# Reordered evictions, an earlier head of keys, earlier bias work and clock fillers in an RWKV and cross-attention kernel on eight cores

## The chip, the cores and the metric

The kernel runs on all 8 cores of one Trainium2 chip. Each core takes 2 of the 16 sequences, 256 positions, and no core waits for another. The time is the device time of the slowest core, in microseconds.

## What is computed

Two blocks in a row, both on `x` [16, 128, 512] with `ctx` [16, 128, 512] as context. The first is an RWKV block:

```python
xa = ln(x); sx = shift(xa) - xa                       # ctx[:, 1] ahead of the first position
xxx = tanh((xa + sx * maa_x) @ maa_w1)                # 5 x 32
xk, xw, xv, xr, xg = xa + sx * (maa_stack + xxx @ maa_w2)
w = exp(-exp(time_decay + tanh(xw @ td_w1) @ td_w2))
r, k, v, g = xr @ Wr.T, xk @ Wk.T, xv @ Wv.T, silu(xg @ Wg.T)
# per head of 16, step by step over the 128 positions
a = k[:, None] * v[None, :];  out = r @ (u * a + s);  s = a + w[:, None] * s
x1 = x + (groupnorm(out) * g) @ Wo.T
x = x1 + sigmoid(xr2 @ Wfr.T) * (relu(xk2 @ Wfk.T) ** 2 @ Wfv.T)
```

The second is two layers of cross-attention with 16 heads of 128 over `ctx` (one more key and value from a bias each), then an MLP 512 to 2048 to 512 with gelu:

```python
for i in 1, 2:
    x = x + attention(ln(x) @ wq + bq, ctx @ wk + bk, ctx @ wv + bv) @ wo + bo
x = x + gelu(ln(x) @ w_fc1 + b_fc1) @ w_fc2 + b_fc2
```

## The kernel before

A core keeps `x` and all that lies between with features on the 128 partitions: 4 chunks of 128 features by 256 positions. Everything is written out by hand for each engine, in its order, with semaphores between; SyncE issues all DMAs on one queue.

**Order of the work.** Layer norm of `x`; keys and values of attention heads 0 and 1 (`early_head`, plain float32 straight from the raw weights, which needs only `ctx`); the rank-32 mixes (L956), whose products `mix_product` (L877, L880) contract over 32 rows only; the decay through `td1` (64 columns, L966) and `td2` (L970); the projections W_K, W_V, W_R (`project`, L859) and W_G (L922); the recurrence; group norm, W_O, second norm and the three feed-forward projections. Then attention: `turn(n)` is the seam with the norm before layer n (n = 2: before the MLP), `head(g)` one of 32 heads, with weights split by ScalarE (`split_high`, L269) and VectorE (`split_low`, L274) into two parts of reduced precision and three matmuls for each pair of tiles.

**The keys and values** of the 32 attention heads are made one at a time wherever TensorE has time, numbered `u`. All key products go to one PSUM bank, `K_B`, all value products to another, `V_B`. So key `u` waits for the eviction of key `u` - 1 (`k_out`, by ScalarE in `key_out`, L315), value `u` for `v_out` (L323, in attention VectorE, L319). Heads 0 and 1 are made before the mixes, `RECUR_HEADS` within the recurrence, 8 to 11 up to the second norm, 12 on in attention by `KV_TURN` (at the seams), `KEY_AT` and `VALUE_AT` (head `g` makes key `u`). A table `STEPS` is built from these, and from it a planner `split_steps` says at which head ScalarE and VectorE split which weight unit, and in which order SyncE loads them into a ring of 10. Raw weights needed early are listed in `EARLY`, in the order of their loading, with a slot each.

**The recurrence** goes over 4 chunks with 8 pairs of state rows each, 32 pairs `p`. For each pair TensorE spreads `v` over the partitions (L993, L994), VectorE multiplies by `k` (`inflow_pair`, L698), scans twice (L708) and weighs by `r` (L716), and TensorE reads the result out (L1006), four pairs later. VectorE adds `own_term` (L723) and `gn_center` (L727) when a chunk has gone through. In between TensorE issues the gate's last two columns and the products of `RECUR_HEADS`, evenly by `RECUR_PRODUCTS`. ScalarE works in steps `u` of two pairs: it sets the first column of the inflow (L631), then, at `u` = 7, 11 and 15, squares the centred chunk for the group norm (`gn_square`, L569, waiting for `gn_centered`), then empties the banks that `recur_outs(u)` names (at `u` = 11: key 5; at 12: value 5).

**Clock fillers.** `keep_clock` issues matmuls without use in a wait: at the start (L900) and at the seams of attention (L1362).

Of the kernel before, what the change touches and what calls it, by code (L numbers as in the profile page):

```python
# [13 lines left out]
def bundle(name, **fields):  # L14
# [48 lines left out]
RECUR_HEADS = range(2, 8)  # L63
KV_TURN = (([], [], [], [12], [13]), ([], [22], [], [23], [24]), ([], [], [], [], []))
KEY_AT = {2 * i: 14 + i for i in range(8)} | {H + 2 * i: 25 + i for i in range(7)}
# [3 lines left out]
EARLY = ([(("k", 0), 9, 0), (("v", 0), 9, 1)]  # L69
         + [(("r", n, half), 5 + n, half) for n in (W_K, W_V, W_R, W_G) for half in range(2)]  # L70
         + [((kind, pair), pair - 1, half) for pair in range(1, 5) for half, kind in enumerate("kv")]
# [336 lines left out]
def recurrent_programs(nc, s, psum, sb, early_sb, sem, ins):  # L408
# [123 lines left out]
    def sync(sp):  # L532
        sp.dma_start(x[:, :, :], ins.x).then_inc(x_loaded, 16)
        sp.dma_start(const[:, :, :], ins.const).then_inc(s.const_loaded, 16)
        sp.dma_start(vec[:, :, :], ins.r_vec).then_inc(vec_loaded, 16)
        sp.dma_start(small[:, :], ins.small).then_inc(small_loaded, 16)
        sp.dma_start(s.cols[:, :], ins.a_cols).then_inc(s.cols_loaded, 16)
        sp.dma_start(v_rows[0:PAIRS, :, :], ins.v_rows).then_inc(s.cols_loaded, 16)
        sp.dma_start(v_rows[s.LOW:s.VB, :, :], ins.v_rows).then_inc(s.cols_loaded, 16)
        sp.dma_start(kv_raw, ins.ctx).then_inc(s.kv_loaded, 16)  # L540
        s.load_early(sp, 0)
        s.load_early(sp, 1)
        for dst, src in ((mix1[:, :, :], ins.mix1), (mix2[:, :], ins.mix2), (mix2g[:, :], ins.mix2g),
                         (td1[:, :, :], ins.td1), (td2[:, :], ins.td2)):
            sp.dma_start(dst, src).then_inc(mix_const_loaded, 16)
        s.load_early(sp, 2)
        s.load_early(sp, 3)
        for i, room in enumerate(sel_raw):
            sp.dma_start(room[:, :, :].rearrange("p c t -> p (c t)"), ins.sel_v[i]).then_inc(sel_v_loaded[i], 16)
        for n in range(4, 10):  # L550
            s.load_early(sp, n)
        sp.dma_start(sel_r[:, :, :], ins.sel_r).then_inc(sel_loaded, 16)
        sp.dma_start(heads[:, :], ins.heads).then_inc(sel_loaded, 16)
        sp.dma_start(s.norm_vec[:, :, :, :], ins.a_vec).then_inc(s.norm_vec_loaded, 16)
        for n in range(10, len(EARLY)):
            s.load_early(sp, n)
# [4 lines left out]
    def scalar(act):  # L561
# [30 lines left out]
        round_sel(0)  # L592
        act.wait_ge(td_mm, 1)
        nc.scalar.activation(tw, BB[0][0:DD, :], ACT.Tanh).then_inc(td_tanh, 1)
        act.wait_ge(zero_ready, 1)
# [29 lines left out]
        for u in range(NU):  # L625
            c, q = divmod(u, NJ)
            if u >= 2:
                act.wait_ge(scanned, (u - 1) * 2)
            elif u:
                act.wait_ge(diag_ready, C)  # L630
            nc.scalar.activation(inflow[u % 2][:, :, :, 0], state0[:, c, q * JQ:q * JQ + JQ, :], ACT.Copy  # L631
                                 ).then_inc(first_set, 1)
            if u >= 2 * NJ - 1 and q == NJ - 1:
                gn_square(c - 1)
            if u == 0:
                act.wait_ge(proj_out, C)
                gate_out(0)
                gate_out(1)
            for kind, head in recur_outs(u):
                outs[kind](act, head)  # L640
        for kind, head in recur_outs(NU):
            outs[kind](act, head)
# [42 lines left out]
    def vector(dve):  # L685
# [44 lines left out]

        dve.wait_ge(x_loaded, 16)
# [3 lines left out]
        dve.wait_ge(s.const_loaded, 16)  # L735
        s.prepare_biases(dve, v_rows, v_diff, pair_col)
# [111 lines left out]
    def tensor(pe):  # L848
# [59 lines left out]

        def gate_product(c, some=range(C)):

            for kc in some:
                if kc == 0:
                    if c >= 2:
                        pe.wait_ge(proj_out, 4 * C + c - 1)
                    elif c == 0:
                        pe.wait_ge(mixed, len(MIXES))
                        pe.wait_ge(k_out, 2)
                    else:
                        pe.wait_ge(v_out, 2)
                unit, off = ("r", W_G, kc // 2), (kc % 2) * PIECE + c * P  # L920
                s.wait_early(pe, unit)
                mm = nc.tensor.matmul(GATE_B[c % 2], s.early(unit)[:, off:off + P], inputs[W_G][:, kc, :], start=kc == 0,  # L922
                                      stop=kc == C - 1)
# [28 lines left out]
        for done, dst, cols in ((0, BB[0], slice(0, P)), (1, BB[1][0:DM, :], slice(P, 5 * DM))):  # L952
# [4 lines left out]
            mm.then_inc(rank_mm, 1)  # L957
        pe.wait_ge(rank_tanh, 2)
        mix_product(0)
        for n, f in enumerate(MIXES):  # L960
            if n + 1 < len(MIXES):
                mix_product(n + 1)
            if f == MIX_W:
                pe.wait_ge(mixed, 1)
                for c in range(C):
                    mm = nc.tensor.matmul(BB[0][0:DD, :], td1[:, c, :], m[n % 2][:, c, :], start=c == 0, stop=c == C - 1)  # L966
                mm.then_inc(td_mm, 1)
                pe.wait_ge(td_tanh, 1)
# [78 lines left out]
        pe.wait_ge(fr_gate, C)  # L1047
        pe.wait_ge(x2_ready, C)
# [4 lines left out]
def attention_programs(nc, s, psum, sb, sem, out):  # L1053
# [229 lines left out]
    def tensor(pe):  # L1283
# [80 lines left out]
        def turn(n):  # L1364
            behind_probs, behind_context, behind_output, behind_mean, behind_var = KV_TURN[n]
            if n:
                turn_probs(n * H - 1)
                output(n * H - 2)
                make_keys(behind_probs)
                context(n * H - 1)  # L1370
                make_keys(behind_context)
                output(n * H - 1)
# [203 lines left out]
```

## Time and profile before

| | |
|---|---|
| three timed runs | 504.45, 531.16, 540.45 us (median 531.16) |
| the profiled execution | 488.11 us |
| its span, slowest core (7) | 486.3 us |
| spans of the eight cores | 479.1 to 486.3 us |
| mean granted TensorE clock | 0.964 (core 7) to 0.985 |
| busy: TensorE, VectorE, ScalarE | 453.1 (93%), 302.8 (62%), 218.3 us (45%) |
| DMA | 56.26 MB, mean 116 GB/s |
| matmul of 256 columns, mean | 280 to 298 ns in attention and MLP |

The profile is of one execution on its slowest core, and all times within it are counted from that core's first instruction. On core 7 the stages lie so: norm and first heads up to 22 us, mixes and decay to 41, projections to 74, recurrence to 158, the rest of the RWKV block to 209, attention layers to 318 and 424, MLP to 486. The granted clock is a share of 2.4 GHz; 0.50 is 1.2 GHz.

### The profile page before, as it was taken

To read this page: it belongs to the slowest core of one execution; us is meant where nothing else is said; L and a number is where in the kernel's file an instruction comes from. 1 tells how busy PE (TensorE), PEld (TensorE's weight loads), DVE (VectorE), ACT (ScalarE), POOL (GpSimd) and SP (SyncE) were. 2 spreads that over 40 slices of the span, in tenths; PEclk is the share of its full clock that TensorE was granted. 3 is DMA by queue.
4 is the path that set the end of the run, shared out by engine and by line. 5 is a ranking of instruction groups with operands and counts; after the bars stand their busy time and mean duration, and the time that the engine had idled before them with its cause. 6 is when DMAs were issued, how large, how long until landed. Compare 5 with 4: busy or idle time off the path is not lost.

```text
span 486.3 us, 7664 instructions; the slowest of 8 cores (479.1 to 486.3 us)
## 1 busy us (share of the span) xinstructions
PE 453.1 (93%) x2932; PEld 408.6 (84%) x2932; DVE 302.8 (62%) x589; ACT 218.3 (45%) x521; POOL 0.3 (0%) x5
## 2 busy tenths in 40 slices
PE   7999999989798999988999999898999999699996
PEld 6757888868686788877999999787999999578996
DVE  3642258999798648265676575576765754465553
ACT  3413331010112526336666576637665764357661
POOL 0000000000000000000000000000000000000000
PEclk9877999999799999998999999999999999799999
DMA  8999542010101020232445363531353635303401
GB/s 219 324 321 340 161 165 86 1 43 2 43 1 43 1 87 1 88 133 84 129 134 173 96 208 97 167 129 44 131 173 94 210 92 172 98 32 128 132 1 44
DMA packets 16355, 56.26 MB, mean 116 GB/s; under 512 B 2112, under 2 KB 2496, under 8 KB 16192
## 3 DMA queue, kind: packets, MB, share of 16 engines
q1 hardware_dynamic: 16320, 55.78, 35.7%
q8 instruction: 24, 0.39, 0.4%
q14 instruction: 11, 0.09, 0.1%
HBM read 55.25 MB, written 0.52 MB: 115 GB/s over the span
## 4 chain that ended last, share of the span: by engine, by line
PE 72%; DVE 17%; ACT 4%; issue 4%; DMA 2%; SPq 1%; DVEq 0%; ACTq 0%
PE psum L1345 14%; PE psum L1291 12%; PE psum L859 10%; PE psum L341 5%; PE psum L355 5%; DVE r_m L708 3%; PE psum L1308 3%; DVE r_inflow L698 3%; PE psum L369 3%; DVE r_sx L708 3%; PE psum L1327 3%; PE psum L385 3%; PE psum L877 2%; DMA whole<-in_weights 2%; PE psum L1317 1%
## 5 line engine op out<-in xcount | busy, mean ns | idle before, releaser
L274 DVE TENSOR_TENSOR w_lo<-raw,w_hi 128x1024 fp32r<-128x1024 f32 x68 | 81.5, 1217 | 8.3 <-ACT w_hi L269 8.2
L269 ACT ACTIVATE w_hi<-raw 128x1024 fp32r<-128x1024 f32 x68 | 69.7, 1055 | 3.1 <-DMA raw<-in_weights 3.1
L1345 PE MATMUL psum<-a_c_hi,w_hi 128*128 128x256 f32 x192 | 57.3, 298 | 2.7 <-DVE a_c_lo L282 1.4
L1291 PE MATMUL psum<-a_h_hi,w_hi 128*128 128x256 f32 x192 | 55.0, 287 | 3.5 <-DVE a_h_lo L278 3.0
L1345 PE MATMUL psum<-a_c_hi,w_lo 128*128 128x256 f32 x192 | 54.8, 285 | 0.0
L1345 PE MATMUL psum<-a_c_lo,w_hi 128*128 128x256 f32 x192 | 54.7, 285 | 0.0
L1291 PE MATMUL psum<-a_h_hi,w_lo 128*128 128x256 f32 x192 | 53.8, 280 | 0.0
L1291 PE MATMUL psum<-a_h_lo,w_hi 128*128 128x256 f32 x192 | 53.7, 280 | 0.0
L1121 ACT ACTIVATE a_prob<-psum,a_neg_max 128x128 f32<-128x128 f32 x64 | 23.1, 365 | 53.4 <-DVE a_neg_max L1200 53.4
L1291 PEld LDWEIGHTS psum<-a_h_hi,w_hi 128*128 128x128 f32 x192 | 36.2, 189 | 6.1 <-issue 3.2
L1345 PEld LDWEIGHTS psum<-a_c_hi,w_hi 128*128 128x128 f32 x192 | 37.1, 193 | 3.9 <-issue 3.9
L1345 PEld LDWEIGHTS psum<-a_c_lo,w_hi 128*128 128x128 f32 x192 | 37.1, 193 | 0.0
L1345 PEld LDWEIGHTS psum<-a_c_hi,w_lo 128*128 128x128 f32 x192 | 36.9, 192 | 0.0
L1291 PEld LDWEIGHTS psum<-a_h_lo,w_hi 128*128 128x128 f32 x192 | 36.2, 189 | 0.0
L1291 PEld LDWEIGHTS psum<-a_h_hi,w_lo 128*128 128x128 f32 x192 | 36.1, 188 | 0.0
L369 PE MATMUL psum<-r_ctx,whole 128*128 128x256 f32 x96 | 26.3, 402 | 5.4 <-ACT k L315 3.4
L1196 DVE TENSOR_REDUCE a_row_max<-psum 128x2 f32<-128x256 f32 x32 | 13.5, 421 | 21.6 <-PE psum L1308 21.6
L631 ACT ACTIVATE r_inflow<-r_small 128x8 f32<-128x8 f32 x16 | 3.4, 215 | 51.8 <-DVE r_m L708 30.6
L762 DVE SCALAR_TENSOR_TENSOR r_m<-psum,r_vec,r_sx 128x256 f32<-128x256 f32 x20 | 8.6, 479 | 28.5 <-PE psum L877 22.3
L385 PE MATMUL psum<-raw,r_ctx 128*128 128x256 f32 x96 | 25.5, 394 | 0.0
L341 PE MATMUL psum<-kv_hi,w_hi 128*128 128x256 f32 x80 | 25.0, 313 | 0.0
L698 DVE TENSOR_TENSOR r_inflow<-r_k_t,psum 128x508 f32<-128x508 f32 x32 | 21.6, 676 | 5.4 <-PE psum L994 3.8
(183 smaller groups left out, 1046.1 us busy)
## 6 DMA issues: line engine op xcount, KB each, us to landing
raw<-in_weights SPq DMA_DIRECT2D x82, 512.0 KB, 3.6
whole<-in_weights SPq DMA_DIRECT2D x14, 512.0 KB, 15.0
r_sel_r<-in_sel_r SPq DMA_DIRECT2D x1, 1024.0 KB, 19.8
x<-in_x SPq DMA_DIRECT2D x1, 512.0 KB, 3.7
r_ctx<-in_ctx SPq DMA_DIRECT2D x1, 512.0 KB, 7.1
r_gate<-in_sel_v SPq DMA_DIRECT2D x1, 512.0 KB, 11.9
r_k_t<-in_sel_v SPq DMA_DIRECT2D x1, 512.0 KB, 13.2
out<-x SPq DMA_DIRECT2D x2, 256.0 KB, 2.1
```

Source lines behind the costliest of these rows:

```text
L269: nc.scalar.activation(w_high[n % RING][:, :], raw[n % RING][:, :], ACT.Copy).then_inc(w_hi, 1)
L274: nc.vector.tensor_tensor(w_low[n % RING][:, :], raw[n % RING][:, :], w_high[n % RING][:, :].bitcast(F32), ALU.subtract).then_inc(w_lo, 1)
L341: mm = nc.tensor.matmul(K_B, wp[a][:, off + c * P:off + c * P + P], kv[b][:, c, :], start=c == 0 and i == 0, stop=c == C - 1 and i == len( ...
L355: mm = nc.tensor.matmul(V_B, kv[b][:, c, s * L:s * L + L], wp[a][:, c * 2 * K:c * 2 * K + 2 * K], start=False, stop=c == C - 1 and i == le ...
L369: mm = nc.tensor.matmul(K_B, early(unit)[:, off:off + P], ctx[:, c, :], start=c == 0, stop=c == C - 1)
L385: mm = nc.tensor.matmul(V_B, ctx[:, c, s * L:s * L + L], early(unit)[:, c * 2 * K:c * 2 * K + 2 * K], start=False, stop=c == C - 1)
L698: nc.vector.tensor_tensor(pair_of(inflow, p)[:, :, :, 1:L], seqs(k_t, c)[:, :, 0:L - 1].unsqueeze(1).broadcast_to([P, 2, GB, L - 1]), SPRE ...
L708: scan = nc.vector.tensor_tensor_scan(pair_of(states, p)[:, j, :], decay[:, p // PC, :, :].rearrange("p b t -> p (b t)"), pair_of(inflow, ...
L859: mm = nc.tensor.matmul(banks[c], s.early(unit)[:, off:off + P], inputs[n][:, kc, :], start=kc == 0, stop=kc == C - 1)
L1121: nc.scalar.activation(prob[b2][:, b, :], S_B[:, b * L:b * L + L], ACT.Exp, scale=SCALE, bias=neg_max[b2][:, b:b + 1], accum_out=row_sum[b ...
L1291: mm = nc.tensor.matmul(dst, wp[a][:, off + c * P:off + c * P + P], src[b][:, c, :], start=c == 0 and i == 0, stop=c == C - 1 and i == len ...
L1345: mm = nc.tensor.matmul(out_bank(c), wp[a][:, PIECE + c * P:PIECE + c * P + P], src[b][:, :], start=False, stop=last and c % 2 == 1 and i ...
```

## The change

- `gn_square` is placed behind the evictions of `recur_outs` in ScalarE's step.
- Head 2 leaves the recurrence. Its key and value are made in four parts of two chunks each among the mixes: a part of the key before the wait for the tanh of the rank products, one behind the first mix product, a part of the value before the decay's first product and one before the wait for its tanh. ScalarE empties both banks there, and `round_sel(0)` moves behind them. `EARLY` loads key pair 1 ahead of W_K and value pair 1 behind it.
- The loads of `v_rows`, `const` and `cols` are issued ahead of `x`, and `prepare_biases` stands ahead of the centring on VectorE.
- In the second attention layer the keys 25 to 31 are made one head later each, and so the values.
- Fillers: four float32 products before the wait for `x2_ready` at the end of the RWKV block, and twice 8 fillers in the turn before the MLP.

```diff
-RECUR_HEADS = range(2, 8)
+RECUR_HEADS = range(3, 8)
-KEY_AT = {2 * i: 14 + i for i in range(8)} | {H + 2 * i: 25 + i for i in range(7)}
+KEY_AT = {2 * i: 14 + i for i in range(8)} | {H + 1 + 2 * i: 25 + i for i in range(7)}
-EARLY = ([(("k", 0), 9, 0), (("v", 0), 9, 1)]
-         + [(("r", n, half), 5 + n, half) for n in (W_K, W_V, W_R, W_G) for half in range(2)]
-         + [((kind, pair), pair - 1, half) for pair in range(1, 5) for half, kind in enumerate("kv")]
+EARLY = ([(("k", 0), 9, 0), (("v", 0), 9, 1), (("k", 1), 0, 0)] + [(("r", W_K, half), 5, half) for half in range(2)]
+         + [(("v", 1), 0, 1)] + [(("r", n, half), 5 + n, half) for n in (W_V, W_R, W_G) for half in range(2)]
+         + [((kind, pair), pair - 1, half) for pair in range(2, 5) for half, kind in enumerate("kv")]
...
     def sync(sp):
+        sp.dma_start(v_rows[0:PAIRS, :, :], ins.v_rows).then_inc(s.cols_loaded, 16)
+        sp.dma_start(v_rows[s.LOW:s.VB, :, :], ins.v_rows).then_inc(s.cols_loaded, 16)
+        sp.dma_start(const[:, :, :], ins.const).then_inc(s.const_loaded, 16)
+        sp.dma_start(s.cols[:, :], ins.a_cols).then_inc(s.cols_loaded, 16)
         sp.dma_start(x[:, :, :], ins.x).then_inc(x_loaded, 16)
-        sp.dma_start(const[:, :, :], ins.const).then_inc(s.const_loaded, 16)
...
-        s.load_early(sp, 2)
-        s.load_early(sp, 3)
+        for n in range(2, 6):
+            s.load_early(sp, n)
...
         nc.scalar.activation(th_g, BB[1][0:DM, :], ACT.Tanh).then_inc(rank_tanh, 1)
-        round_sel(0)
+        s.key_out(act, 2)
         act.wait_ge(td_mm, 1)
         nc.scalar.activation(tw, BB[0][0:DD, :], ACT.Tanh).then_inc(td_tanh, 1)
+        s.early_value_out(act, 2)
+        round_sel(0)
...
-            if u >= 2 * NJ - 1 and q == NJ - 1:
-                gn_square(c - 1)
             if u == 0:
...
             for kind, head in recur_outs(u):
                 outs[kind](act, head)
+            if u >= 2 * NJ - 1 and q == NJ - 1:
+                gn_square(c - 1)
...
+        dve.wait_ge(s.const_loaded, 16)
+        s.prepare_biases(dve, v_rows, v_diff, pair_col)
         dve.wait_ge(x_loaded, 16)
         dve.wait_ge(t_mean, 1)
...
-        dve.wait_ge(s.const_loaded, 16)
-        s.prepare_biases(dve, v_rows, v_diff, pair_col)
...
+        def head_part(product, head, half):
+            for c in (2 * half, 2 * half + 1):
+                product(pe, head, ctx, c)
...
-                        pe.wait_ge(k_out, 2)
+                        pe.wait_ge(k_out, 3)
                     else:
-                        pe.wait_ge(v_out, 2)
+                        pe.wait_ge(v_out, 3)
...
+        head_part(s.early_key, 2, 0)
         pe.wait_ge(rank_tanh, 2)
         mix_product(0)
+        head_part(s.early_key, 2, 1)
         for n, f in enumerate(MIXES):
             if n + 1 < len(MIXES):
                 mix_product(n + 1)
             if f == MIX_W:
+                head_part(s.early_value, 2, 0)
                 pe.wait_ge(mixed, 1)
...
                 mm.then_inc(td_mm, 1)
+                head_part(s.early_value, 2, 1)
                 pe.wait_ge(td_tanh, 1)
...
         pe.wait_ge(fr_gate, C)
+        for _ in range(4):
+            nc.tensor.matmul(s.K_B, ones_e, ctx[:, 0, :], start=True, stop=True)
         pe.wait_ge(x2_ready, C)
...
                 make_keys(behind_probs)
+                if n == ATT:
+                    keep_clock(8)
                 context(n * H - 1)
                 make_keys(behind_context)
+                if n == ATT:
+                    keep_clock(8)
                 output(n * H - 1)
```

## Rows read from the trace of the kernel before

**Rows 1.** The page, chain that ended last: its shares of the span by engine.

```profile
PE 72%; DVE 17%; ACT 4%; issue 4%; DMA 2%; SPq 1%; DVEq 0%; ACTq 0%
```

**Rows 2.** Windows, core 7: stretch, length, busy us, granted clock, DMA share, GB/s.

```profile
14.00:18.00 4.00, 4.00 (x13) 3.27 (x12) 3.70 (x8) 2.44 (x5) 0.00 (x0) 0.57 1.03 312
22.00:28.00 6.00, 5.54 (x25) 3.53 (x23) 0.63 (x2) 3.37 (x5) 0.00 (x0) 1.00 1.01 339
28.00:36.00 8.00, 7.43 (x18) 4.29 (x18) 5.32 (x9) 0.48 (x2) 0.00 (x0) 0.57 1.00 322
...
38.00:46.00 8.00, 8.00 (x22) 5.97 (x22) 2.98 (x5) 2.92 (x6) 0.00 (x0) 0.57 1.00 334
```

**Rows 3.** Windows of core 3, mix stage.

```profile
38.00:42.00 4.00, 4.00 (x12) 2.90 (x11) 2.53 (x5) 1.47 (x3) 0.00 (x0) 0.58 0.97 319
```

**Rows 4.** Chain in order of time, mixes and projections: start us, us, what.

```profile
22.18 3.58 PE psum L956 x16
...
41.01 9.22 PE psum L859 x32
...
52.15 7.10 PE psum L859 x32
```

**Rows 5.** Timeline of the recurrence, step 11: start us, us, instruction, idle before it.

```profile
127.69 0.42 ACT L569 ACTIVATE r_k_t<-r_og 128x256 f32<-128x256 f32 x1 [5.41 <-DVE r_og L727]
128.02 0.46 ACT L315 ACTIVATE k<-psum,k_bias 128x256 f32<-128x256 f32 x1
...
128.62 2.04 PE L369 MATMUL psum<-r_ctx,whole 128*128 128x256 f32 x4 [3.44 <-ACT k L315]
...
133.33 0.68 DVE L698 TENSOR_TENSOR r_inflow<-r_k_t,psum 128x508 f32<-128x508 f32 x1 [3.31 <-PE psum L994]
```

**Rows 6.** Waits of VectorE, cores 7 and 5: total us, times, longest.

```profile
DVE r_inflow L698 <- PE psum L994: 3.8, 3, 3.3
...
DVE r_inflow L698 <- PE psum L994: 1.3, 2, 1.1
```

**Rows 7.** Timeline of the front, VectorE and TensorE.

```profile
8.24 1.41 DVE L734 TENSOR_TENSOR r_inflow<-x,psum 128x256 f32<-128x256 f32 x4 [7.11 <-PE psum L868]
...
13.09 2.40 PE L369 MATMUL psum<-r_ctx,whole 128*128 128x256 f32 x8 [1.93 <-DMA whole<-in_weights]
...
13.28 1.74 DVE L739 RECIPROCAL r_r_t<-r_r_t 128x256 f32<-128x256 f32 x1
...
18.34 1.67 DVE L691 SCALAR_TENSOR_TENSOR r_inflow<-r_sx,r_vec,r_xa 128x256 f32<-128x256 f32 x4
```

**Rows 8.** The page, DMA issues: size and median us from issue to landing.

```profile
whole<-in_weights SPq DMA_DIRECT2D x14, 512.0 KB, 15.0
...
x<-in_x SPq DMA_DIRECT2D x1, 512.0 KB, 3.7
```

**Rows 9.** Chain in order of time: start of the second layer, last turn.

```profile
332.01 0.71 PE psum L1308 x4
...
337.01 0.71 PE psum L1308 x4
...
338.29 1.43 PE psum L355 x12
...
418.93 0.87 PE psum L1327 x4
...
420.96 2.91 PE psum L1345 x12
```

**Rows 10.** Timeline, ScalarE at head 16 and TensorE at the last two heads.

```profile
334.58 2.01 ACT L269 ACTIVATE w_hi<-raw 128x1024 fp32r<-128x1024 f32 x2
...
411.01 0.44 PE L1317 MATMUL psum<-const,a_prob 128*128 128x128 f32 x2 [0.66 <-DVE a_prob L1211]
...
416.12 0.44 PE L1317 MATMUL psum<-const,a_prob 128*128 128x128 f32 x2 [2.07 <-DVE a_prob L1211]
```

**Rows 11.** Waits of TensorE, 160 to 236 us.

```profile
PE psum L1377 <- DVE x L845: 2.2, 1, 2.2
```

More of the change, by code:

```diff
@@ L532, in sync @@
     def sync(sp):
+        sp.dma_start(v_rows[0:PAIRS, :, :], ins.v_rows).then_inc(s.cols_loaded, 16)
+        sp.dma_start(v_rows[s.LOW:s.VB, :, :], ins.v_rows).then_inc(s.cols_loaded, 16)
+        sp.dma_start(const[:, :, :], ins.const).then_inc(s.const_loaded, 16)
+        sp.dma_start(s.cols[:, :], ins.a_cols).then_inc(s.cols_loaded, 16)
         sp.dma_start(x[:, :, :], ins.x).then_inc(x_loaded, 16)
-        sp.dma_start(const[:, :, :], ins.const).then_inc(s.const_loaded, 16)
         sp.dma_start(vec[:, :, :], ins.r_vec).then_inc(vec_loaded, 16)
         sp.dma_start(small[:, :], ins.small).then_inc(small_loaded, 16)
-        sp.dma_start(s.cols[:, :], ins.a_cols).then_inc(s.cols_loaded, 16)
-        sp.dma_start(v_rows[0:PAIRS, :, :], ins.v_rows).then_inc(s.cols_loaded, 16)
-        sp.dma_start(v_rows[s.LOW:s.VB, :, :], ins.v_rows).then_inc(s.cols_loaded, 16)
         sp.dma_start(kv_raw, ins.ctx).then_inc(s.kv_loaded, 16)
@@ L545, in sync @@
             sp.dma_start(dst, src).then_inc(mix_const_loaded, 16)
-        s.load_early(sp, 2)
-        s.load_early(sp, 3)
+        for n in range(2, 6):
+            s.load_early(sp, n)
         for i, room in enumerate(sel_raw):
             sp.dma_start(room[:, :, :].rearrange("p c t -> p (c t)"), ins.sel_v[i]).then_inc(sel_v_loaded[i], 16)
-        for n in range(4, 10):
+        for n in range(6, 12):
             s.load_early(sp, n)
@@ L554, in sync @@
         sp.dma_start(s.norm_vec[:, :, :, :], ins.a_vec).then_inc(s.norm_vec_loaded, 16)
-        for n in range(10, len(EARLY)):
+        for n in range(12, len(EARLY)):
             s.load_early(sp, n)
```

## The prediction

> **What bounds the kernel now.** The chain on the page is read first: 72% of the span stands on TensorE and 17% on VectorE [rows 1], and the VectorE part is nearly all one stretch, the recurrence, from 74 to 152 us. So a microsecond taken from another engine counts only where TensorE or the recurrence's VectorE waits for it. The windows of the mix stage come second [rows 2]: from 22 to 46 us TensorE is busy nearly all the time, and yet in two stretches of 8 us its granted clock is 0.57, between the levels of 1.2 and 2.4 GHz and mostly at the lower. The timeline of the recurrence is third [rows 5]: there one stall stands out. The front, the seam into the second attention layer and the turn before the MLP are read last [rows 7 to 11].
>
> **Recurrence: squares behind evictions, and one head less.** At `u` = 11 ScalarE starts its square at 127.69 only because VectorE's centring ended then; the eviction of a key bank, queued behind it, runs at 128.02, and TensorE, which has waited for that bank 3.44 us, begins at 128.62. VectorE gets its next product at 133.33, after 3.31 us idle [rows 5]. Over the whole stage VectorE waits 3.8 us in 3 waits for these products on core 7 and 1.3 us on core 5 [rows 6]. The edit puts `recur_outs` first. What now stands behind the square is only the next `first_set`, and `gn_variance` in TensorE's queue, four pairs later. Head 2's eight products also leave the stage: 48 instead of 56 products over 32 pairs, so by the arithmetic of `RECUR_PRODUCTS` no bank emptied at `u` = 11 is needed before pair 24. Either edit alone removes the 3.3 us. The 0.3 us waits follow the same stall and should go too; I leave the short one at the start. Term: -3.6 us on core 7. Bounds: -1.1 (a core that stalls like core 5) and -3.8. Taking head 2's TensorE work out brings nothing more, as VectorE sets the pace there.
>
> **Mix stage: head 2 comes in.** Head 2 is 16 matmul records of key and value and two of bias. W_V's projection, at the full clock, is 32 records in 7.10 us, 0.22 each [rows 4]; so 18 cost at most 4.0 and, the bias ones being cheaper, I take 3.7 us. TensorE's idle time in 22 to 36 us is (6.00 - 5.54) + (8.00 - 7.43) = 1.0 us [rows 2], in the waits where the four parts are put. So 2.7 us lie on the path at the full clock. At that clock the waits for VectorE and ScalarE would be longer than the trace shows, since these don't speed up; from the order of the work I put what could be hidden at 2.0, so 1.7 is the lower bound of the cost.
>
> Against it stands the clock. Work lost to it is 0.43 x 8 + 0.43 x 8 = 6.9 us [rows 2]. W_K's projection shows it: 9.22 us against 7.10 for the same 32 records [rows 4]. The head's parts fill the waits around the 32-row mix products and the 64-column decay product with 128 x 128 work. If the clock held at 2.4 GHz throughout, the stage would gain 6.9 - 1.7 to 2.7 = 4.2 to 5.2 us. If nothing changes in the clock, the value half (8 records, 0.22 each) costs double, and the stage loses 3.7 + 1.8 - 1.0 = 4.5 us. Between these I take a case that a core of this run shows: core 3 still has 4 us at 0.58 in 38 to 42 us [rows 3], a loss of 1.7. Term: 2.7 - 6.9 + 1.7 = -2.5 us; bounds -5.2 and +4.5.
>
> What the row shows and a page of the Trainium skill can be weighed here. The rows have TensorE idle for 0.57 us in all in 28 to 36 us, at a clock of 0.57 [rows 2]. The Trainium skill, TensorE: Matmul & The Clock Gate, section "Loop structure matters more than you think", says that VectorE's copies out of PSUM between matmuls leave the engine warm and that long DMA waits cool it. By that, there is no wait here worth filling, and the stage would come out at the +4.5 above. The trace disagrees in so far as the clock fell with neither a DMA wait nor a long gap.
>
> The parts bring TensorE new waits, for two loads and for `k_out` and `v_out` of head 1; all mix products are queued behind them, so what came late there would count in full. `("k", 1)` is now the third weight load, issued right behind the mix constants by 9 us, `("v", 1)` the sixth, some 2 us on; with the page's median of 15.0 us to landing [rows 8] that is 24 and 26 us, for uses at about 26 and 31. W_K to W_G come one or two places later, 512 KB each at 322 GB/s [rows 2], so up to 3.3 us; TensorE waited for no weight after its first head, and I put it at nothing. ScalarE's rounding of the first selection moves behind the decay's tanh and is 1 us that comes before the four exponentials; W_K's first product waits for these, and TensorE has the third mix's eight products in between. Nothing, within 0.3 us.
>
> **Front: biases and x.** The issue of x moves from first to fifth, past two small ones, the constants and the columns: four issues of about 0.47 us, 1.9 us later; x landed 3.7 us after its issue [rows 8]. VectorE's bias block, from the centring's end at 9.65 to the reciprocal at 13.28, then lies ahead of the centring, which began at 8.24 [rows 7], and in exchange the reciprocal no longer waits for it. From centring to reciprocal needs about 3.6 us (11.8 would have been possible), so a centring at up to 9.7 loses nothing. Behind it, TensorE's first head waits for its weights until 13.09, whatever x does, and `mix_x` was ready at 20.0 when TensorE came for it at 22.0 to 22.2: 2.0 us of cover [rows 4, 7]. Were the block to begin only at 8.2, the centring would come at 11.9 and the reciprocal 2.2 us later: 0.2 us past the cover. TensorE's waits here shift, and 4 us at 0.57 follow [rows 2]: that may go (-1.7) or come again. Term: 0; bounds -1.7 and +1.9.
>
> **Second layer: the keys one head later.** `KEY_AT` moves keys 25 to 31 from heads 16, 18, ... to 17, 19, ... At head 16 the key product (about 1.4 us) goes, and only one unit instead of two is split there. The score of head 17 had to wait for ScalarE's query, behind 2.01 us of splitting from 334.58 [rows 9, 10]. Now one unit is split, so the splitting ends some 1.0 us sooner, and 0.2 sooner again as ScalarE no longer empties the key: the score begins at 335.8 instead of 337.01, -1.2. At the end a value product of 1.55 us (12 records of 1.43 and the bias) falls into head 30, where TensorE was idle 0.66 us [rows 9, 10]: +0.9, less 0.5 for output and transposes that then follow without a gap. Term: -0.8; bounds -1.7 and +0.3.
>
> **Fillers.** The four before `x2_ready` are eight records of 0.22, 1.8 us, in a wait of 2.2 us [rows 11]: nothing; without that cover they would cost 1.8. The two groups of eight in the last turn are different. One record costs 0.12 at the full clock (12 in 1.43) and 0.24 at the lower (12 in 2.91) [rows 9]. The first group stands between `output(30)` and `context(31)`; the wait of 2.07 us lies before it [rows 10], and its context begins at 418.93 with ScalarE's copy done: it is on the path, 0.95 at the full clock, 1.9 at the lower. The second fits the wait of about 1.2 us for `c_lo`. The clock could be back for the last product, 2.91 down to 1.43, which leaves 0.4. Term +0.9; bounds +0.4 and +1.9.
>
> **Sum.** -3.6 - 2.5 + 0 - 0.8 + 0.9 = -6.0. The profiled execution is 488.11 us, so 482.1, a ratio of 0.988. The three runs are 504.45 to 540.45, all longer than the profiled one; their median is 531.16, and 0.988 of it is **524.6 us**.
>
> **Rivals.**
> A. The clock in the mixes is as before and the head only costs: 4.5 - 3.6 - 0.8 + 0.9 = +1.0, 489.1 profiled, 532.2 on the median. The rule of the Trainium skill above would have it so. It speaks for it that TensorE was busy 93% of 28 to 36 us already; against it, that dense stretches (46 us on) never lose the clock. Slower than before from a stage cost of 3.5 us on. Chance 0.23.
> B. The clock comes back entirely, in the front too: -5.2 - 3.6 - 1.7 - 0.8 + 0.4 = -10.9, 477.2, or 519.3. For it: no core keeps its clock in the mixes, so all have this to gain. Chance 0.17.
> C. The stall in the recurrence doesn't go but moves, as to another bank: -2.5 - 0.8 + 0.9 = -2.4, 485.7, or 528.5. Against it: the order of ready times above. Chance 0.10.
> The forecast has 0.50.
>
> **Range and chances.** Its own range is 522 to 528 on the median. The runs of one kernel lie 504 to 540 apart, and 0.988 of these is 498 to 534; with the profiled level of 477 to 489 below it, 480 to 537 holds all but the ends. About 2% is what a measurement of this kernel can tell from no change. Only B is faster than that (-2.2%), and the forecast where other cores' clocks add to it: 0.23. Slower by over 2% (over +10 us) needs A and a clock lost anew: 0.08. Within: 0.69.
>
> **What would show it.** In the recurrence no VectorE wait for a spread over 0.5 us, and its stage shorter by 3 to 4 us. In the mixes the granted clock of 28 to 46 us, and W_K in 7.1 us rather than 9.2, with recurrence beginning 2 to 3 us earlier. The reciprocal by 13.3. Head 17's score, 5.0 us behind head 16's [rows 9], comes 3.8 us behind it. In the last turn `context(31)` some 1 us later behind `output(30)`. I am wrong if x lands so late that the first mixes wait for VectorE, or if the clock drops in the recurrence with its thinner filling.

## The result, and the profile after

In six executions of the changed kernel the median is 482.74 us (482.07 to 501.20). The kernel before, run beside it, has a median of 503.63 (six executions, 486.82 to 540.45, the three shown above among them). The ratio of comparable executions is **0.9896 [0.9866, 0.9926]**: about 1% faster, less than the 2% that count as a difference. (In many executions of either kernel two or more cores are disturbed: their mean granted clock is about 0.92 or less, in the profiled ones because they run at 0.81 for 100 us and more, and they take 10 us or more longer; such cores are left out of every comparison here.)

The profiled execution took 482.88 us. Its page:

```profile
span 481.1 us, 7711 instructions; the slowest of 8 cores (478.3 to 481.1 us)
PE 453.3 (94%) x2956; PEld 406.7 (85%) x2956; DVE 302.6 (63%) x589; ACT 217.9 (45%) x521; POOL 0.3 (0%) x5
...
PE 70%; DVE 19%; ACT 5%; issue 4%; DMA 1%; SPq 0%; DVEq 0%; ACTq 0%
...
whole<-in_weights SPq DMA_DIRECT2D x14, 512.0 KB, 13.1
...
x<-in_x SPq DMA_DIRECT2D x1, 512.0 KB, 5.8
```

Nothing in the shares tells of the change [rows 1]; `x` alone stands out, 5.8 us from issue to landing instead of 3.7 [rows 8]. The stages say more. They are cut where a core starts the rank products, where VectorE starts its first and ends its last `inflow_pair`, at the group norm's spread over the heads, and at each seam; each number is the median of the eight cores in one profiled execution.

| stage, us | before | after | |
|---|---|---|---|
| start to rank products | 20.6 | 22.2 | +1.6 |
| mixes, decay, projections | 51.3 | 48.6 | -2.7 |
| recurrence on VectorE | 76.9 | 73.1 | -3.8 |
| tail of the recurrence | 14.2 | 15.7 | +1.5 |
| rest of the RWKV block | 44.5 | 44.4 | -0.1 |
| first attention layer | 107.9 | 108.4 | +0.5 |
| second attention layer | 105.3 | 105.7 | +0.4 |
| MLP | 57.4 | 57.8 | +0.4 |

The medians of the last output product are 478.0 and 475.5, those of the slowest core 481.8 and 476.6.

**The mixes.** Windows of core 0 after (stretch, length, busy us of PE, PEld, DVE, ACT and POOL with instructions, granted clock, DMA share, GB/s), the last two behind the recurrence:

```profile
28.00:36.00 8.00, 8.00 (x35) 5.08 (x33) 5.91 (x10) 0.85 (x2) 0.00 (x0) 1.00 1.01 339
38.00:46.00 8.00, 8.00 (x37) 6.76 (x38) 2.89 (x5) 3.85 (x9) 0.00 (x0) 1.00 0.97 319
144.00:148.00 4.00, 1.98 (x8) 1.07 (x7) 4.00 (x7) 2.58 (x4) 0.00 (x0) 1.00 0.15 58
148.00:152.00 4.00, 3.83 (x9) 2.08 (x10) 0.72 (x2) 0.00 (x0) 0.00 (x0) 0.57 0.00 0
```

The clock is 1.00 where core 7 before had 0.57 [rows 2]. Six of the eight cores hold it from 20 us to the recurrence; cores 3 and 7 fall once, at 37 and 40 us. Before, no core held it. The chain of core 0 shows the price, the four parts of head 2 all on it, and W_K at the full clock:

```profile
25.99 1.06 PE psum L369 x4
27.05 1.92 PE psum L879 x8
28.97 1.06 PE psum L369 x4
...
32.27 0.87 PE psum L385 x4
...
35.01 1.06 PE psum L385 x4
...
39.91 7.11 PE psum L861 x32
```

**The recurrence.** VectorE's only wait for a spread on core 7, 74 to 152 us, and the timeline of the step where it stood still 3.31 us before [rows 5, 6]:

```profile
DVE r_inflow L700 <- PE psum L1004: 0.2, 1, 0.2
```

```profile
126.60 0.42 ACT L569 ACTIVATE r_k_t<-r_og 128x256 f32<-128x256 f32 x1 [5.15 <-DVE r_og L729]
126.92 0.20 ACT L633 ACTIVATE r_inflow<-r_small 128x8 f32<-128x8 f32 x1
127.02 0.46 ACT L315 ACTIVATE k<-psum,k_bias 128x256 f32<-128x256 f32 x1
...
127.79 1.02 PE L385 MATMUL psum<-raw,r_ctx 128*128 128x256 f32 x4
```

The square still stands right ahead of a key's eviction, but it is one of the next step, and TensorE has a value product to do meanwhile. The stage is 73.1 us on every core, from 74.3 (core 5) to 77.2 (core 6) before.

The stall before had two parts. Windows of core 7, then of core 5, in the kernel before:

```profile
126.00:134.00 8.00, 5.38 (x15) 4.51 (x16) 4.69 (x10) 1.15 (x4) 0.00 (x0) 0.57 0.08 34
126.00:134.00 8.00, 4.57 (x26) 4.14 (x26) 6.85 (x13) 1.22 (x5) 0.00 (x0) 1.00 0.13 53
```

On all eight cores TensorE waits 3.4 us for the key bank. On core 5 the granted clock stays at 1.00 and VectorE stands still for 1.1 us. On the seven others the clock falls to its lower level around the end of this wait, and VectorE stands still for 2.1 to 3.3 us. After, and in experiment 5 below, neither the wait nor the fall is there; in experiments 6 and 7, where the squares still stand first, 1.7 us of the wait is left, without a fall and at no cost to VectorE.

**The front.** Core 0, timeline of the first layer norm after:

```profile
2.57 0.43 SPq L537 DMA_DIRECT2D x<-in_x  x1
...
8.28 3.54 PE L870 MATMUL psum<-x,const 128*128 128x256 f32 x8 [2.32 <-DMA x<-in_x]
...
11.94 1.42 DVE L738 TENSOR_TENSOR r_inflow<-x,psum 128x256 f32<-128x256 f32 x4 [1.91 <-PE psum L870]
...
15.60 1.75 DVE L741 RECIPROCAL r_r_t<-r_r_t 128x256 f32<-128x256 f32 x1 [2.25 <-ACT r_r_t L576]
```

`x` lands at about 8.3 and the mean product, under way by 6.9 us on every core before, starts there; on five of the eight cores it takes 3.1 to 3.8 us instead of 2.0, as the clock has fallen (8 to 12 us of core 0: 0.57). The centring comes at 11.9 and the reciprocal at 15.6, against 8.24 and 13.28 on core 7 before [rows 7].

### The profile page after: what moved, and what is told of

It is laid out like the page before. It is cut to its first block, busy times and chain, and to the rows that moved or that the text cites. A ratio compares the mean times of both kernels' runs of the same rounds, so it can differ in the third digit from the quotient of the medians.

```text
span 481.1 us, 7711 instructions; the slowest of 8 cores (478.3 to 481.1 us)
## 1 busy us (share of the span) xinstructions
PE 453.3 (94%) x2956; PEld 406.7 (85%) x2956; DVE 302.6 (63%) x589; ACT 217.9 (45%) x521; POOL 0.3 (0%) x5
## 4 chain that ended last, share of the span: by engine, by line
PE 70%; DVE 19%; ACT 5%; issue 4%; DMA 1%; SPq 0%; DVEq 0%; ACTq 0%
PE psum L1357 14%; PE psum L1303 13%; PE psum L861 10%; PE psum L355 5%; PE psum L341 5%; DVE r_sx L710 4%; DVE r_m L710 4%; DVE r_inflow L700 4%; PE psum L1320 3%; PE psum L1339 3%; PE psum L385 2%; PE psum L369 2%; PE psum L879 2%; PE psum L870 1%; PE psum L1329 1%
## 5 line engine op out<-in xcount | busy, mean ns | idle before, releaser
L1208 DVE TENSOR_REDUCE a_row_max<-psum 128x2 f32<-128x256 f32 x32 | 13.5, 422 | 21.4 <-PE psum L1320 21.4
L369 PE MATMUL psum<-r_ctx,whole 128*128 128x256 f32 x96 | 24.7, 381 | 0.0
L1218 DVE TENSOR_TENSOR a_denom<-a_row_sum,a_bias_exp 128x2 f32<-128x2 f32 x32 | 5.2, 161 | 31.0 <-ACT a_bias_exp L1135 31.0
```

Source lines behind the costliest of these rows:

```text
L369: mm = nc.tensor.matmul(K_B, early(unit)[:, off:off + P], ctx[:, c, :], start=c == 0, stop=c == C - 1)
```

## The experiments

The theory after the comparison: the recurrence and the clock in the mixes give 6.5 us on the median core; late loads in the front, the fallen clock behind the recurrence and the fillers of the turn give back about 4. Rivals: the recurrence's gain is the squares' alone; the biases, not the loads, delay the front; the losses are chance states of the clock. All but the last three kernels ran on one chip, the last three on another, each group with executions of the kernel before among them. Single stages are compared by the medians over cores. The spans of all undisturbed cores of all executions, as mean and standard error: 481.2 ± 0.2 us before, 479.1 ± 0.2 after. Where cores are counted over several kernels, it is in the one profiled execution of each.

**1. Front as before**: loads and bias block in their old places.

```diff
-        dve.wait_ge(s.const_loaded, 16)
-        s.prepare_biases(dve, v_rows, v_diff, pair_col)
         dve.wait_ge(x_loaded, 16)
...
+        dve.wait_ge(s.const_loaded, 16)
+        s.prepare_biases(dve, v_rows, v_diff, pair_col)
```

> The changed kernel, with the order of the first seven loads and of VectorE's bias work as before. Theory (x is late): in the changed kernel x lands 5.6 to 6.3 us after an issue at 2.56, TensorE waits 1.6 to 2.4 us for it, and the rank products begin at 22.2 us (median of the cores) rather than 20.6. Undoing it should bring x's mean to about 6 us, the rank products back to 20.6 +- 0.5 and the kernel 1 to 2 us below the changed one. Rival (the clock and the head's weights set the first heads anyway): the rank products come at 22 us as before on cores 4, 5 and 7, and the time is within 0.5 us of the changed kernel.

The rank products start at 20.0 us (19.2 to 20.7), 2.3 earlier than after; all behind them is unchanged (mixes 48.6, recurrence 73.1). The undisturbed cores' spans are 476.7 ± 0.5, 2.4 under the changed kernel's. Core 0, the same lines as above:

```profile
6.25 1.89 PE L870 MATMUL psum<-x,const 128*128 128x256 f32 x8
8.26 1.42 DVE L736 TENSOR_TENSOR r_inflow<-x,psum 128x256 f32<-128x256 f32 x4 [7.13 <-PE psum L870]
...
12.05 1.99 PE L369 MATMUL psum<-r_ctx,whole 128*128 128x256 f32 x8 [0.88 <-DMA whole<-in_weights]
...
13.30 1.75 DVE L741 RECIPROCAL r_r_t<-r_r_t 128x256 f32<-128x256 f32 x1
```

So this edit costs what the front lost, and some 0.6 us of the 2.3 is the clock, which no core loses ahead of the rank products here and three lost before. By the time of the slowest core it isn't shown: the one execution without a disturbed core took 484.44 us.

**2. No fillers in the last turn.** Both groups go; the edit of one of them:

```diff
-                if n == ATT:
-                    keep_clock(8)
```

> The changed kernel without the two groups of eight fillers in the turn before the MLP. Theory of the prediction: the first group lies on the path, so without it the stretch from the seam of the second layer to the mean before the MLP is 0.4 to 0.95 us shorter. Rival: the clock, which is low for 3.4 us there on most cores with the fillers, stays low for 6.8 us without them as it did on four cores before, and the stretch is up to 1 us longer.

Where the clock holds, the second layer takes 103.1 to 103.3 us instead of 104.2 (core 7 after, the only one there; 104.0 to 104.2 in the other kernels with new keys and fillers): the fillers cost 1.0. The undisturbed cores' spans are 478.6 ± 0.6, which does not resolve it. The clock still falls at about 410 us on four of eight cores, with fillers on seven. Over all kernels here it falls in the last 14 us of this layer on 38 of 64 cores with the fillers and on 25 of 40 without: no protection shows. In the chain of core 7 after, the first group stands where the prediction had it:

```profile
410.80 1.66 PE psum L1357 x12
412.46 0.96 PE psum L1374 x8
413.42 0.46 PE psum L1339 x4
```

**3. Keys of the second layer as before.**

```diff
-KEY_AT = ... | {H + 1 + 2 * i: 25 + i for i in range(7)}
+KEY_AT = ... | {H + 2 * i: 25 + i for i in range(7)}
```

> The changed kernel with keys 25 to 31 at heads 16, 18, ... again. Theory of the prediction: the score of head 17 comes 1.2 us later and the last heads have 0.4 us less to do on the path, so the second layer is 0.8 us longer. Rival: the shift brings nothing, the layer is within 0.3 us.

The scores of heads 16 and 17 in the chains of core 0, after and then here:

```profile
326.57 0.73 PE psum L1320 x4
330.25 0.71 PE psum L1320 x4
```

```profile
328.13 0.71 PE psum L1320 x4
...
333.11 0.71 PE psum L1320 x4
```

3.68 us apart against 4.98 (before 5.00 [rows 9]). For the whole layer: cores with a held clock take 104.1 before (old keys, no fillers) and 103.1 in experiment 2 (new keys, no fillers), so the shift is worth 1.0. This kernel's own cores all lose the clock in this layer and take 106.2 to 106.7, against 105.4 to 106.2 on those that lose it after. All four executions had disturbed cores (499.26 to 501.81 us); the spans of the others are 481.4 ± 0.3, 2.3 over the changed kernel, so more than the layer explains.

**4. No fillers before `x2_ready`.**

```diff
-        for _ in range(4):
-            nc.tensor.matmul(s.K_B, ones_e, ctx[:, 0, :], start=True, stop=True)
```

> The changed kernel without the four float32 fillers ahead of the wait for x2_ready. Theory of the prediction: they lie in a wait of 2.2 us and cost and bring nothing, so within 0.3 us. Rival: they cause or prevent the low clock that the changed kernel shows at 215 to 221 us on seven cores (before: on three, and on one at 206); without them that stretch is absent or is elsewhere, worth up to 1.7 us either way.

TensorE's wait for `x2_ready`, core 3, after and here:

```profile
PE psum L1393 <- DVE x L847: 0.4, 1, 0.4
```

```profile
PE psum L1391 <- DVE x L847: 2.2, 1, 2.2
```

The fillers lie in the wait to 0.4 us and cost nothing: 479.1 ± 0.6 and 479.1 ± 0.2 (all five executions had disturbed cores, 500.23 to 502.79 us). But they seem to have an effect. In the kernels without them (before, 4, 5 and 6) the clock falls within 1.5 us of the end of this wait on 6 of 30 undisturbed cores, and the first layer then takes 108.8 to 110.1 us; in the kernels with them it does so on none of 68. A gain of that size is not resolved in the spans.

**5. Squares behind the evictions, alone**, on the kernel before:

```diff
-            if u >= 2 * NJ - 1 and q == NJ - 1:
-                gn_square(c - 1)
             if u == 0:
...
             for kind, head in recur_outs(u):
                 outs[kind](act, head)
+            if u >= 2 * NJ - 1 and q == NJ - 1:
+                gn_square(c - 1)
```

> The kernel before with one edit: the squares behind the evictions. Theory (ready times): VectorE's wait of 3.3 us for the spread at pair 24 goes by this edit alone, and the 32 products of L698 begin within 73.1 us, as in the changed kernel, not 76.8; the kernel is 3.5 us shorter, if the clock stays. Rival (the clock after the recurrence): the low clock at 148 to 152 us of the changed kernel comes from the end of that wait rather than from the head that left, so it appears here too and takes 1.5 us back in the 14 us behind the recurrence.

The recurrence is 73.1 us, the whole gain of that stage; the undisturbed cores' spans are 479.4 ± 0.7, 1.8 under before. The mixes take 52.1 us (51.3 before) and differ by core: six cores lose 5.1 to 8.5 us of work to the clock and core 3 1.7, while core 7 never loses it and takes 45.7. Its window:

```profile
26.00:46.00 20.00, 19.30 (x84) 14.45 (x83) 10.98 (x20) 6.18 (x15) 0.00 (x0) 1.00 1.00 322
```

That gives head 2's price without the clock, from this one core: 48.6 - 45.7 = 2.9 us. It also shows that TensorE's small waits there don't force the clock down.

**6. Head 2 among the mixes, alone**: the changed kernel with the squares first, the front's loads and biases, the keys and all fillers as before.

> The kernel before with head 2 among the mixes alone (its loads, waits and evictions included; squares ahead of evictions, loads and biases, keys and fillers as before). Theory: from the rank products to the first L698 48.6 us on all cores with the clock at its upper level, rather than 51.2; and as no bank emptied at step 11 is needed before pair 24, the recurrence takes 73.1 us here too, although the squares still stand first. Rival: the squares still hold a bank up and the recurrence is 74 us or more. With the low clock at 148 to 152 us the stage behind is 15.3 to 15.7 us if the thinner filling is its cause, 14.2 if not.

Mixes 48.6 on six cores, 51.9 on cores 2 and 5, where the clock fell at 37 to 44 us; 3.5 less than in 5 by the median. The recurrence is 73.0, although the squares are first. The clock falls behind the recurrence on all eight cores and the tail takes 15.5 us (14.9 to 15.8), against 14.2 by the median in 5, where it falls on three; that speaks for the thinner filling as a cause. The ratio to before is 0.995 [0.9909, 0.9992], the spans are 478.6 ± 0.3.

The kernels together show what the head does to the clock. In the two without it in the mixes (before and 5) the clock falls 6 to 9 us behind the start of the rank products on 15 of 16 cores. In the eleven with it, it does so on none of 78 undisturbed cores; a fall at 17 to 18 us behind that start stays on 28 of them.

**7. The changed kernel with the squares first.**

```diff
+            if u >= 2 * NJ - 1 and q == NJ - 1:
+                gn_square(c - 1)
             if u == 0:
```

> The changed kernel with the squares ahead of the evictions again. Theory: nothing changes, 73.1 us of recurrence, because head 2 has left it and the order of the products keeps 2 pairs between an eviction and its use. Rival: the wait is back, 76 us.

Recurrence 73.0 us. The rival by which only the order of the squares can end the stall falls: either edit does, as the prediction said, and the second adds nothing to this stage. The ratio to before is 0.9973 [0.9900, 1.0047], and the spans are 480.4 ± 0.2, 1.3 over the changed kernel. In the profiled execution that is rank products at 23.7 and a clock lost once in the mixes on six cores, both ahead of the edited line; what makes it so over eleven executions stays open.

**8. Key 8 between the last pairs.** Behind the recurrence's last pairs TensorE only reads out what VectorE has weighed. The products of key 8 go there, one for each pair, instead of behind `gn_average`:

```diff
                 for n in range(RECUR_PRODUCTS[p], RECUR_PRODUCTS[p + 1]):
                     early_product(n)
+            else:
+                s.early_key(pe, 8, ctx, p - NP)
...
         gn_average(C - 1)
-        for c in range(C):
-            s.early_key(pe, 8, ctx, c)
```

> The changed kernel with the four chunks of key 8 issued in the last four pairs' readouts instead of behind the last mean: the same work, 1.7 us of TensorE, in the waits of 0.6 to 1.6 us at 143 to 150 us. Theory (the clock falls because TensorE is busy less than half of 144 to 148 us): the low clock at 147 to 152 us goes and the stage from the last L698 to the spread of the group norm is 13.5 to 14.2 us instead of 15.7. Rival (the phase of the clock decides, or the chain through ScalarE and VectorE does): the stage stays at 15 us or more.

Core 0, windows behind the recurrence:

```profile
144.00:148.00 4.00, 2.74 (x12) 1.75 (x10) 4.00 (x8) 1.99 (x4) 0.00 (x0) 1.00 0.36 131
148.00:152.00 4.00, 3.40 (x13) 2.10 (x14) 2.71 (x5) 0.59 (x1) 0.00 (x0) 1.00 0.00 0
```

The tail takes 13.9 us, the clock holds on six cores of eight instead of two; on cores 2 and 3 it falls somewhat later. With head 2 out of the recurrence and key 8 in its old place the clock falls 2.4 to 4.8 us behind the last `inflow_pair` on 45 of 62 undisturbed cores; with key 8 moved (8 and 11) on none of 16, four of which lose it some 10 us behind. So what lost 1.5 us there was the clock, and TensorE's work in this stretch decides whether it falls early. On the whole it isn't resolved: spans 478.7 ± 0.2 against 479.1 ± 0.2 (ratio to before 0.9941 [0.9905, 0.9977]), and the front of this run started its rank products 0.5 us later.

**9 and 10. The front's two halves.** In 9 the bias block is back behind the centring and the loads stay as changed; in 10 the loads are back and the bias block stays ahead. The edit of 9 is the one shown at 1; that of 10:

```diff
-        sp.dma_start(v_rows[0:PAIRS, :, :], ins.v_rows).then_inc(s.cols_loaded, 16)
-        sp.dma_start(v_rows[s.LOW:s.VB, :, :], ins.v_rows).then_inc(s.cols_loaded, 16)
-        sp.dma_start(const[:, :, :], ins.const).then_inc(s.const_loaded, 16)
-        sp.dma_start(s.cols[:, :], ins.a_cols).then_inc(s.cols_loaded, 16)
         sp.dma_start(x[:, :, :], ins.x).then_inc(x_loaded, 16)
+        sp.dma_start(const[:, :, :], ins.const).then_inc(s.const_loaded, 16)
...
+        sp.dma_start(s.cols[:, :], ins.a_cols).then_inc(s.cols_loaded, 16)
+        sp.dma_start(v_rows[0:PAIRS, :, :], ins.v_rows).then_inc(s.cols_loaded, 16)
+        sp.dma_start(v_rows[s.LOW:s.VB, :, :], ins.v_rows).then_inc(s.cols_loaded, 16)
```

> The changed kernel with VectorE's bias block behind the centring again, but with the loads in the new order. Theory (x is late, and the bias block now fills VectorE's wait for it): the reciprocal then has to wait for the block, 1.4 us or so later than in the changed kernel, and the rank products come at 23.5 us or later on the median of the cores (22.2 in the changed kernel). Rival (only TensorE's two heads set the rank products): 22.2 as before.

> The changed kernel with the first loads in the order of before and the bias block still ahead of the centring. Theory: the columns and rows of the bias land at 6.5 to 7.7, the block ends at 10.9 to 11.4 and the centring waits for it, 2.5 to 3 us later than in the kernel before; the reciprocal comes at about 14.8, and the rank products at 21 to 22.5, between the old order (19.9) and the new. Rival (the place of x's load is all that costs): 19.9 to 20.6, as with both undone.

Core 0 of 9 (biases back), then of 10 (loads back):

```profile
8.49 1.97 PE L870 MATMUL psum<-x,const 128*128 128x256 f32 x8 [1.86 <-DMA x<-in_x]
10.57 1.41 DVE L736 TENSOR_TENSOR r_inflow<-x,psum 128x256 f32<-128x256 f32 x4 [9.44 <-PE psum L870]
...
14.47 1.23 DVE L308 CAST pair_sel<-r_sx 128x2048 fp32r<-128x2048 f32 x1
15.62 1.75 DVE L741 RECIPROCAL r_r_t<-r_r_t 128x256 f32<-128x256 f32 x1
```

```profile
6.47 2.08 PE L870 MATMUL psum<-x,const 128*128 128x256 f32 x8
8.11 0.19 DVE L296 TENSOR_TENSOR k_bias<-cols 128x32 f32<-128x32 f32 x1 [2.56 <-DMA r_sx<-in_v_rows]
...
11.54 1.41 DVE L738 TENSOR_TENSOR r_inflow<-x,psum 128x256 f32<-128x256 f32 x4
...
15.60 1.75 DVE L741 RECIPROCAL r_r_t<-r_r_t 128x256 f32<-128x256 f32 x1 [2.66 <-ACT r_r_t L576]
```

The reciprocal comes at 15.6 in both, as after, for different reasons. In 9 `x` lands late and the bias block then stands between centring and reciprocal. In 10 the mean is ready at 8.5, but VectorE waits for `v_rows` until 8.11 and centres at 11.54, behind the block. Rank products at 23.8 and 22.9 us, spans 479.6 ± 0.7 and 479.5 ± 0.4. Neither half alone gives anything back; the two together (1) give 2.4. The question whether it was the loads or the biases has the answer that each suffices for the delay.

**11. The version that follows**: the changed kernel with 1, 2 and 8.

> Front as before (loads and biases), key 8 in the readouts of the last four pairs, no fillers in the turn before the MLP, all else of the change kept. By the sum of the single runs, core means: -2.4 (front), -1.5 (key 8, where the clock holds), -1.0 (fillers), so 474.5 to 476 us for the mean of undisturbed cores and 477.5 to 480.5 us for the slowest, against 482.5 for the changed kernel. Rival: the low clock moves to another place each time something is filled, and the result is within 1.5 us of the changed kernel.

The two executions without a disturbed core took 480.16 and 480.53 us, beside 486.90 and 488.07 of the kernel before on the same chip; the changed kernel's four comparable ones had been 482.07 to 482.88. Core spans are 476.3 ± 0.3: 2.8 under the change, 4.9 under before, and a little over the 474.5 to 476 expected. Rank products 20.2, recurrence 73.1, tail 13.9, second layer 104.1. In the mixes four cores kept their clock and four lost it (50.2 to 51.9 us against 48.6), so 1.6 to 3.3 us are still to be had there. With two such executions there is no interval for the ratio.

## Why the prediction was right and where it failed

**The absolute time failed**: 524.6 us forecast, its own range 522 to 528, and 482.74 measured. The step that failed is the last of the sum: "0.988 of it is 524.6" took the median of three executions, 531.16, for the level of the kernel after, though it lay 43 us above the profiled one. Further executions of the kernel before came to 486.82 and 488.37, as the profile had it, and times like those of the three (504.45 to 540.45) are found only where cores are disturbed. The likeliest value should have stood at the profiled level, and the median's in the range, as in the wide one of 480 to 537.

The sum on the profiled execution, 488.11 - 6.0 = 482.1, met that level within 0.7 us, and the ratio of 0.988 lies within [0.9866, 0.9926]. That is in part luck. The terms were read on core 7, the slowest before, with the most clock to get back; the median core gained 2.5 us and not 6.0. Core 7 itself gained 7.0, and another core is the slowest after. And two places that the sum puts at nothing cost 1.6 and 1.5 us on the median core.

**Recurrence, -3.6: -3.8.** Right, and so its remark that either edit alone would do (5, 6, 7). Rival C is out. What the account did not have is that only part of the 3.8 us was the late bank itself: core 5, which kept its clock, lost 1.2 us against the 73.1 of after, and the seven others, whose clock fell with the wait, 2.8 to 4.2.

**Mixes, -2.5: -2.7.** The mechanism was right, the close number is partly luck. The head was put at 2.7 and cost 2.9. The clock was to give 6.9 and keep 1.7, net 5.2, a figure of core 7. On the median core the fallen clock had cost 51.3 - 45.7 = 5.6 and all of it came back. Core 7 itself went from 52.1 to 50.2, -1.8, with one stretch at the low clock left: that is the case that was forecast, with less to give back (52.1 - 45.7 = 6.4). Rival A, a clock as before, is out: in the mixes six of eight cores hold 1.00 once the short waits are filled, and the early fall is gone on all of the 78 cores counted in experiment 6. Rival B, the clock back in the front too, is out as well: there it fell on more cores than before. Behind the recurrence the clock of core 0 falls to 0.57 after 4 us in which TensorE was busy 1.98 and waited for VectorE alone; filled with key 8 it holds. The Trainium skill, TensorE: Matmul & The Clock Gate, section "Loop structure matters more than you think", has copies out of PSUM leave the engine warm and long DMA waits cool it; here the trace differs in both places, since no DMA wait stood before either fall: in the mixes TensorE was idle for at most 0.5 us at a time (core 7 before, 20 to 36 us), behind the recurrence for at most 1.6 us, waiting for VectorE. A short wait doesn't always act, though: core 7 of experiment 5 held its clock without any filling.

**Front, 0 (bounds -1.7 and +1.9): +1.6.** This is the wrong term among the five. The step "x landed 3.7 us after its issue" was carried over to a place behind four other loads, where it is 5.5 to 6.3. The text had 9.7 us as the latest centring without loss and 11.9 for a bias block that starts late. The block ran early enough; the centring came at 11.9 all the same, for `x` landed at 8.3 and the mean product ran at the low clock. "A centring at up to 9.7 loses nothing" was sound: 2.2 us beyond it cost 1.6 to 2.3. On cores 3, 5 and 6, whose mean product kept the clock, the rank products start at 20.7 to 21.4 us, on the others at 22.2 to 23.8; before, at 19.9 to 20.8 on the five that kept it and at 22.0 to 22.9 on the three that did not. So the late landing alone costs about 1.2 us, and it brings the fall more often: ahead of the rank products the clock falls on 47 of 64 cores of the kernels with one or both halves of this edit and on 5 of 40 of those with neither. The prediction's bound of +1.9, for waits that shift and a fall that may come again, held it.

**Tail of the recurrence: +1.5, not foreseen.** The prediction named "if the clock drops in the recurrence with its thinner filling" as a way to be wrong, and priced it at nothing. It dropped just behind, on six cores. TensorE's last key or value product of the stage starts 0.8 us ahead of the last `inflow_pair` on every core before and 2.4 us ahead after. In experiment 5, where all 56 products are in the stage, it is 2.4 us too: so it is the end of the stall, by either edit, that lets TensorE run out of work earlier. The clock then fell on three of eight cores in 5 and on 45 of 62 with the head gone, so the missing head seems to add to it; how much stays open.

**Keys, -0.8: -1.0, and fillers, +0.9: +1.0.** Both right, as were the parts that were looked at: heads 16 and 17 at 3.68 us (3.8 was forecast), the filler group 0.96 (0.95). The fillers before `x2_ready` cost nothing, as forecast, and seem to keep a clock that the prediction didn't look at (experiment 4). That the fillers keep the clock for the last product, which the lower bound of +0.4 allowed, did not happen.

**Left over**: +0.5 in the first layer, +0.4 in the second, where keys and fillers cancel, and +0.4 in the MLP. The first layer takes 107.2 to 107.4 with a held clock in every kernel and 108.3 to 108.7 where it falls once at 210 to 226 us, which is on three cores before, seven after and two in 8. In the second layer the clock is held on three cores before and on one after. No experiment tells here a cause from chance. The MLP wasn't looked into.

By steps: -3.8 - 2.7 + 1.6 + 1.5 - 1.0 + 1.0 = -3.4, with the 1.3 above -2.1, and the medians of the last product say -2.5; medians of stages need not add up to the median of the whole. The slowest core gained 5.2, as core 7, slowest before with three falls of the clock in front and mixes, had the most to get back.

## What to carry to other kernels

A load's time to landing belongs to its place in the queue: before one moves a load that starts the kernel behind others, its latency is to be taken from rows of loads in that place, and the work that waits for it followed to the first instruction with no slack. Real work put into short waits of a stretch with light products can return more clock than it costs (5.6 us for 2.9 here). Taking a stall or work out of another stretch can leave TensorE with less to do behind it and lose the clock there (1.5 us). Where executions of a kernel scatter, a difference is added to the level of the profiled, comparable execution, not to a median with disturbed cores in it.

## What was not expected of the hardware

- With the same program, cores differ in whether the clock falls in the mixes: in experiment 5 core 7 kept 1.00 from 26 to 46 us at TensorE busy 19.30 of 20 us, cores 1, 5 and 6 lost 8.5 us of work there to the lower level.
- The 512 KB of `x` took 3.7 us from issue to landing as the first load and 5.5 to 6.3 us as the fifth, behind small ones.
- Eight fillers in the last turn took 0.96 us and did not keep the clock (it fell on 38 of 64 cores with them, on 25 of 40 without), while four float32 products in the 2.2 us wait for `x2_ready` went with a clock that fell there on none of 68 cores, against 6 of 30.
- A wait of 3.4 us for a bank in the recurrence cost VectorE 1.1 us where TensorE kept its clock and up to 3.3 us where it fell.
